# Sequence block on one NeuronCore: last norm's scale, shift and the output bias folded into the projection's weights

**Profile.** How to read it: one execution, slowest core, us unless ns; L and a number is a source line. 1 busy time by engine, 2 the same in 40 slices (tenths; PEclk the granted TensorE clock), 3 DMA queues, 4 the chain that set the end, 5 groups by cost and what they waited for, 6 DMA issues and landing times.

```text
span 953.8 us, 11779 instructions
## 1 busy us (share of the span) xinstructions
PE 837.3 (88%) x3826; PEld 636.4 (67%) x3826; DVE 735.5 (77%) x1884; ACT 432.6 (45%) x741; POOL 262.9 (28%) x302
## 2 busy tenths in 40 slices
PE   4677767677799999999999999999999999998988
PEld 3565445455577777777777777777666666677776
DVE  5678999999878787879878787878888887455542
ACT  4655554555645454546454555555444443411110
POOL 3534544524222222212222222222222223112210
PEclk8789897887899999999999999999999999999999
DMA  7222211221102121112121211111111111121211
GB/s 265 89 67 78 78 55 56 79 77 45 44 23 69 64 67 67 67 67 67 45 68 66 67 67 45 45 45 45 44 45 45 45 45 44 45 89 45 89 66 45
DMA packets 18706, 61.08 MB, mean 64 GB/s; under 512 B 1939, under 2 KB 3030, under 8 KB 18646
## 3 DMA queue, kind: packets, MB, share of 16 engines
q1 hardware_dynamic: 18596, 60.32, 18.3%
q10 hardware_dynamic: 50, 0.01, 0.0%
HBM read 43.55 MB, written 16.78 MB: 63 GB/s over the span
## 4 chain that ended last, share of the span: by engine, by line
PE 47%; DVE 25%; issue 13%; POOL 7%; ACT 6%; POOLq 0%; ACTq 0%; DVEq 0%
PE bank L1119 8%; PE bank L1121 8%; PE bank L1120 8%; DVE shift L854 5%; PE bank L1257 4%; PE bank L1166 4%; ACT normed L556 3%; PE bank L1106 3%; DVE z L1034 3%; DVE bn L844 3%; POOL rstd L440 3%; PE bank L1239 2%; PE bank L1240 2%; PE bank L1099 2%; PE bank L1113 2%
## 5 line engine op out<-in xcount | busy, mean ns | idle before, releaser
L1119 PE MATMUL bank<-w_hi,x_hi 128*128 128x512 f32 x512 | 209.3, 409 | 2.1 <-DVE x_lo L931 2.1
L1121 PE MATMUL bank<-w_hi,x_lo 128*128 128x512 f32 x512 | 201.1, 393 | 0.0
L1120 PE MATMUL bank<-w_lo,x_hi 128*128 128x512 f32 x512 | 200.4, 391 | 0.0
L440 POOL TENSOR_TENSOR rstd<-var,minus_half 128x4 f32<-128x4 f32 x72 | 74.4, 1033 | 380.0 <-DVE var L849 379.9
L675 ACT ACTIVATE ff<-bank,par 128x512 f32<-128x512 f32 x128 | 84.4, 685 | 155.3 <-PE bank L1247 155.3
L1257 PE MATMUL bank<-ff,W2T 128*128 128x512 f32 x256 | 128.5, 601 | 5.8 <-ACT ff L675 5.8
L872 DVE TENSOR_TENSOR xr<-bank,xr 128x512 f32<-128x512 f32 x128 | 85.1, 686 | 48.9 <-PE bank L1121 48.8
L556 ACT ACTIVATE normed<-bank,shift,rstd 128x128 f32<-128x128 f32 x252 | 94.7, 458 | 46.3 <-DVE shift L854 44.0
L426 POOL TENSOR_TENSOR rstd_w<-var_w,minus_half 128x1 f32<-128x1 f32 x64 | 44.8, 700 | 253.7 <-DVE var_w L831 251.5
L1121 PEld LDWEIGHTS bank<-w_hi,x_lo 128*128 128x128 f32 x512 | 96.5, 188 | 21.7
L1119 PEld LDWEIGHTS bank<-w_hi,x_hi 128*128 128x128 f32 x512 | 96.6, 189 | 20.3 <-DVE x_lo L931 2.3
(11 more groups left out here) (136 smaller groups left out, 1388.7 us busy)
## 6 DMA issues: line engine op xcount, KB each, us to landing
xr<-in_L_attn_x_dram SPq DMA_DIRECT2D x36, 512.0 KB, 4.1
out_dram<-xr SPq DMA_DIRECT2D x32, 512.0 KB, 2.9
xin<-in_L_attn_x_dram SPq DMA_DIRECT2D x26, 512.0 KB, 3.3
xr<-in_L_ffn_w_ortho_dram SPq DMA_DIRECT2D x8, 512.0 KB, 3.4
xr<-n_L_ffn_base_packed_dram SPq DMA_DIRECT2D x8, 256.0 KB, 3.7
xr<-in_L_attn_W_dram SPq DMA_DIRECT2D x1, 1024.0 KB, 5.0
z<-in_L_attn_Win_dram SPq DMA_DIRECT2D x1, 512.0 KB, 8.4
normed<-in_L_attn_Wout_dram SPq DMA_DIRECT2D x1, 512.0 KB, 6.6
```

The source lines that it names most:

```text
L440: nc.gpsimd.tensor_tensor(rstd[:, i, :], var[:, i, :], minus_half[:, :], ALU.pow).then_inc(rstd_ready[i], 1)
L1119: mm(ps, hi, w_h, start=first, stop=False)
L1120: mm(ps, hi, w_l, start=False, stop=False)
L1121: return mm(ps, lo, w_h, start=False, stop=last)
```

**Timings so far.**

| | us |
|---|---|
| median of 3 runs | 954.98 (954.61 to 956.2) |
| span of the profiled execution, first to last instruction | 953.8 |
| PE busy (88%) | 837.3 |
| DVE busy (77%) | 735.5 |
| ACT busy (45%) | 432.6 |
| POOL busy (28%) | 262.9 |
| mean granted clock of TensorE, share of full | 0.959 |

**Task.**

```
h   = layernorm(x) @ Win.T + bin                      # 1024 -> 128
4 x: h = h + scl * conv(silu(norm(h) * ln1_w + ln1_b))  # a decaying complex scan
     h = h + W2 @ silu(W1 @ (norm(h) * ln2_w + ln2_b) + b1) + b2   # 128 -> 512 -> 128
x1  = x + (norm(h) * lnl_w + lnl_b) @ Wout.T + bout    # 128 -> 1024
out = x1 + layernorm(x1) @ (dequantised W + w_ortho).T # 1024 -> 1024
```

**Change tried.** A normalised row sums to zero over its 128 features. So the last norm's rows are written as `normed + 1` (ACT with a constant bias 1.0 in place of `lnl_w` and `lnl_b`), and the direction of the ones carries the constants: the projection's weights become L.T @ Wout.T + (1/128) * bout in every row, with L = (ident - 1/128) * lnl_w + lnl_b / 128. PE makes this once at the end of slot -1 (`fold`: two float32 matmuls with 512 columns for each half, in FF0 and FF1); ACT rounds it into `Wout_hi`, and DVE subtracts the low part (`fold_lo`) in slot 0. POOL's 32 additions (L435) and the load of `bout_rows` go away; a one-row load of `bout` comes in slot -3. The core of the diff:

```diff
+    FOLD_AT = -1
 ...
+        if n == FOLD_AT:
+            take(FF0, ("fold", 0))
+            take(FF1, ("fold", 1))
 ...
+        WoutT = h[:, :, :].rearrange("p a t -> p (a t)")
+        bout_row = z[0:1, :, :].rearrange("p a t -> p (a t)")
 ...
@ SP
+                if n == 1 - AHEAD:
+                    for i in range(2):
+                        b, k = TURN["prep", "Win", i]
+                        sp.wait_ge(filled[b], k + 1)
+                    sp.dma_start(bout_row, bout.rearrange("(a v) -> a v", a=1)).then_inc(bout_loaded, 16)
 ...
-                if n == 2 * (LAYERS - 1):
-                    sp.wait_ge(table_step, TABLE_STEPS * (LEVELS - SHARED_LEVELS) * (LAYERS - 1))
-                    sp.dma_start(bout_rows[:, :], bout.rearrange("(a v) -> a v", a=1).to_broadcast([P, V])).then_inc(bout_loaded, 16)
 ...
@ POOL
+            nc.gpsimd.memset(one_row[:, :], 1.0 / P).then_inc(ident_zeroed, 1)
 ...
-            def bias(mid):
-                if mid is not None:
-                    if mid == 0:
-                        pool.wait_ge(bout_loaded, 16)
-                    pool.wait_ge(xr_loaded[mid % 4], 16 * (mid // 4 + 1))
-                    nc.gpsimd.tensor_tensor(xr[:, mid % 4, :], xr[:, mid % 4, :], bout_rows[:, :],
-                                            ALU.add).then_inc(xr_biased, 1)
 ...
-                bias(middle_of(n + 1))
 ...
@ ACT
-                       "Wout": lambda i: Wout_hi[:, i * HALF:(i + 1) * HALF]}
+                       "Wout": lambda i: WoutT[:, i * HALF:(i + 1) * HALF]}
 ...
+            def fold_out(u):
+                b, k = TURN["fold", u]
+                act.wait_ge(filled[b], k + 1)
+                nc.scalar.activation(Wout_hi[:, u * HALF:(u + 1) * HALF], bank[b][:, :],
+                                     ACT.Copy).then_inc(fold_hi_ready, 1)
 ...
-                    nc.scalar.activation(yn[:, :], bank[b][:, :], ACT.Identity, bias=col("lnl_b"),
-                                         scale=col("lnl_w")).then_inc(fin_hi_ready, 1)
+                    nc.scalar.activation(yn[:, :], bank[b][:, :], ACT.Identity, bias=1.0).then_inc(fin_hi_ready, 1)
 ...
                 for i in range(len(PREP.get(n, []))):
                     prep_out(i, n)
+                if n == FOLD_AT:
+                    for u in range(2):
+                        fold_out(u)
 ...
@ DVE
+            def find_fold():
+                b, k = TURN["params", 1]
+                dve.wait_ge(drained[b], k + 1)
+                dve.wait_ge(ident_ready, 1)
+                vv.tensor_scalar(fold_L[:, :], ident[:, :], -1.0 / P, col("lnl_w"), ALU.add,
+                                 ALU.mult).then_inc(fold_step, 1)
+                vv.tensor_scalar(fold_b[:, :], col("lnl_b"), 1.0 / P, None, ALU.mult).then_inc(fold_step, 1)
+                dve.wait_ge(fold_step, 2)
+                vv.tensor_scalar(fold_L[:, :], fold_L[:, :], fold_b[:, :], None, ALU.add).then_inc(fold_ready, 1)
+
+            def fold_lo():
+                for u in range(2):
+                    b, k = TURN["fold", u]
+                    cols = slice(u * HALF, (u + 1) * HALF)
+                    dve.wait_ge(fold_hi_ready, u + 1)
+                    vv.tensor_tensor(Wout_lo[:, cols], bank[b][:, :], Wout_hi[:, cols].bitcast(fp32),
+                                     ALU.subtract).then_inc(drained[b], 1)
 ...
                 if n == -1:
-                    prep_lo(-2)
+                    find_fold()
 ...
                 if mid is not None:
-                    dve.wait_ge(xr_biased, mid + 1)
+                    dve.wait_ge(xr_loaded[mid % 4], 16 * (mid // 4 + 1))
                     residual("Wout", 0, mid)
 ...
                     vv.tensor_scalar(minus_8_scales[:, :], par[:, PAR["scales"]:PAR["scales"] + OT], -8.0, None,
                                      ALU.mult).then_inc(tables_shared, 1)
+                    fold_lo()
 ...
@ PE
+            def fold():
+                pe.wait_ge(fold_ready, 1)
+                pe.wait_ge(bout_loaded, 16)
+                for u in range(2):
+                    drained_of("prep", "Wout", u)
+                for u in range(2):
+                    cols = slice(u * HALF, (u + 1) * HALF)
+                    ps, full = claim("fold", u)
+                    mm(ps[:, :], fold_L[:, :], WoutT[:, cols], start=True, stop=False)
+                    mm(ps[:, :], one_row[:, :], bout_row[:, cols], start=False, stop=True).then_inc(full, 1)
 ...
                 prep(n)
+                if n == FOLD_AT:
+                    fold()
```

More of the change, by code:

```diff
@@ L194, in sequence_block @@
         par = sb("par", [P, NPAR])
-        bout_rows = sb("bout_rows", [P, V])
+        spare = sb("spare", [P, V])
+        fold_L = sb("fold_L", [P, P])
+        fold_b = sb("fold_b", [P, 1])
+        one_row = sb("one_row", [1, P])
         WinT = sb("WinT", [P, K, P])
@@ L295, in sequence_block @@
         xhat_ready = [sem(f"xhat_ready{i}") for i in range(2)]
-        xr_biased = sem("xr_biased")
+        fold_ready, fold_step, fold_hi_ready = sem("fold_ready"), sem("fold_step"), sem("fold_hi_ready")
         x_hi_ready = sem("x_hi_ready")
@@ L304, in front_buffer @@
                 return [xr[:, 0, :], xr[:, 1, :], xr[:, 2, :], xr[:, 3, :], xin[:, 0, :], xin[:, 1, :],
-                        ff[:, :, :].rearrange("p a t -> p (a t)"), bout_rows[:, :]][t]
+                        ff[:, :, :].rearrange("p a t -> p (a t)"), spare[:, :]][t]
             return xin[:, t % 2, :]
@@ L338, in shifts @@
             return sum(i > 0 or not filling(stage) for stage in range(q + 1))
-        SPLIT = [q for n in sorted(PREP) for q in PREP[n] if q[0] in ("W1", "Wout")]
+        SPLIT = [q for n in sorted(PREP) for q in PREP[n] if q[0] == "W1"]
         block = ctx.enter_context(nc.Block())
@@ L417, in _ @@
             nc.gpsimd.memset(two[:, :], 2.0).then_inc(ident_zeroed, 1)
-            pool.wait_ge(ident_zeroed, 3)
+            nc.gpsimd.memset(one_row[:, :], 1.0 / P).then_inc(ident_zeroed, 1)
+            pool.wait_ge(ident_zeroed, 4)
             nc.gpsimd.affine_select(out=ident[:, :], in_=ident[:, :], compare_op=ALU.not_equal, fill=1.0, base=0,
@@ L482, in double_table @@
                 n = 1 << lev
-                parts = [bout_rows[:, i * HALF:i * HALF + 2 * n].rearrange("p (c j) -> p c j", c=2) for i in range(2)]
+                parts = [spare[:, i * HALF:i * HALF + 2 * n].rearrange("p (c j) -> p c j", c=2) for i in range(2)]
                 for i in range(2):
@@ L730, in _ @@
                         act.wait_ge(filled[bw], kw + 1)
-                    nc.scalar.activation(fin_hi[:, g % BATCH, :], bank[b][:, :], ACT.Identity, bias=col("lnl_b"),
-                                         scale=col("lnl_w")).then_inc(drained[b], 1)
+                    nc.scalar.activation(fin_hi[:, g % BATCH, :], bank[b][:, :], ACT.Identity,
+                                         bias=1.0).then_inc(drained[b], 1)
                 for i in range(len(PREP.get(n, []))):
                     prep_out(i, n)
+                if n == FOLD_AT:
+                    for u in range(2):
+                        fold_out(u)
         @block.vector
@@ L895, in prep_lo @@
                         dve.wait_ge(prep_hi_ready, SPLIT.index((what, i)) + 1)
[L896 to L899, removed]
+                        vv.tensor_tensor(W1_lo[:, i, :], bank[b][:, :], W1_hi[:, i, :].bitcast(fp32),
+                                         ALU.subtract).then_inc(drained[b], 1)
[14 more added lines that the diff above has]
+                    vv.tensor_tensor(Wout_lo[:, cols], bank[b][:, :], Wout_hi[:, cols].bitcast(fp32),
+                                     ALU.subtract).then_inc(drained[b], 1)
             def add_mlp(c):
```

**Predicted.** A chain of latencies bounds the first quarter, PE's own work the rest, where only holes can be won. From 954.98 us, removal takes 34.9 and the start adds 10.0, giving 930.1, range 921 to 942.

**After the run.** New time over old: 0.9707, so faster.

The changed kernel takes **927.13 us** (median of 4 runs, 924.65 to 928.55), against 954.80 (953.87 to 956.2) for the kernel before beside it: a ratio of 0.9707, with an interval of 0.9689 to 0.9724, so 28 us faster. The prediction was 930.1, with a range of 921 to 942. The profiled execution took 928.55 us, of which the span is 926.7.

A forecast was written before the change was run, and what follows sets the result against it.

The forecast's parts named there:

- removal: Whole kernel: taking away POOL's 32 additions and what they block gains 34.9 us, bounds 25.4 and 70.
- constant: ACT's last norm: constant bias in place of a column costs nothing, same two activations of one size, hidden under PE.
- start: Slots 0 to 7: front 4 waits for the fold's bank to be drained, costing 10.0 us, bounds 8 and 13.
- What blocks what: Slot ends: POOL's addition, reading SBUF, blocks DVE's two-input L854 between `rstd` and `normed`, 2.35 us against 0.16.
- L854 is long of itself: Rival: the 2.35 us come from something else there, no hole closes, 965.0 us; chance 0.06.
- Slots 12 to 32: Term given for slots 11 to 32: L1106's 22 waits for `normed` close fully, 18.9 us.
- 0.16 us that the tail's rows added to each shown wait: Tiles 29 to 31: the profile understates a hole, 1.59 us for a wait shown as 1.43.
- slack of at least 0.5 us: Slot end: without the addition `normed` would end at 584.55, before PE's last matmul starts at 585.10.
- two small holes near 416 and 453 us: Slots 16 and 17: holes of 0.66 and 0.89 us, 0.16 added to each, which may close only in part.
- The next wait takes over: Rival, slots 11 to 32: something else ends nearly as late, half of 18.9 stays, 939.6 us; chance 0.12.
- Tail: Slots 33 to 39: the addition blocks L836; PE's seven waits for `z` close, 7 x 1.59 = 11.1 us.
- Slots 8 to 11: Additions of slots 8 and 9 taken at 1.0 us, plus slot 10's hole of 2.09 + 0.16.

The follow-up runs named there:

- the fold in the gap: Changed kernel with the fold moved on PE, ACT and DVE, on PE behind front 4, in banks C_TOK and FF1; 918.38 us, ratio 0.9621.
- e4: Changed kernel plus a POOL instruction in the addition's old place that subtracts one scratch row from itself; 950.03 us, ratio 0.9938.
- e8: Changed kernel plus a full-length POOL instruction in the addition's old place, reading two different inputs; 964.74 us, ratio 1.0109.
- e1_no_addition: Kernel before without POOL's 32 additions, DVE waiting for the load of x, nothing folded; 919.88 us, ratio 0.9617.
- repeated trace: The changed kernel, unaltered, run again beside the other kernels; 926.49 us, ratio 0.9706.
- writing dummy: Changed kernel plus two POOL memsets of a scratch row in the addition's old place, which read nothing; 926.54 us, ratio 0.9708.

**Why the prediction was right, and where it missed.**

By ratios, on 954.98: removal -36.6 and constant -1.7 as measured alone, and the whole **-28.0**, which leaves +10.3 for the start. Measured against the fold in the gap the start is 8.1 us (medians) or 9.1 (traces), so that each of the last two terms is known to some 2 us. The prediction had -34.9, 0 and +10.0.

- **What blocks what.** Shown, from both sides: without the addition, and with it moved, `shift` is never long; with a reading dummy the loss comes back, and 0.5 us more of block bring 0.5 us more of loss a slot. The rival that L854 is long of itself (965.0) is out. That the full-length dummy takes 964.74 is no sign for it: that kernel keeps the start's loss and brings back what the removal took.
- **Slots 12 to 32.** The prediction has 18.1 for their waits (21 of 22, at 0.86 each) and 1.65 for the two small holes near 416 and 453 us, 19.75 in all. Measured: 19.0, of which the removal alone brings 17.5 to 17.7 and the constant the rest. The 0.16 us that the tail's rows added to each shown wait was right (0.87 a slot), and the slack of at least 0.5 us is 0.9. What was wrong is that all 22 waits close. In the four slots with ACT's two final writes ahead of `normed`, the slack that the prediction worked out from one slot (rows 4, which holds no such write) isn't there. In slots 18 and 26 the waits, 0.28 us in the kernel before, are as long without the addition. "The next wait takes over" is out as a whole (it stood for half of 18.9), but in these four slots it is what happened.
- **Tail.** 11.1 forecast, 12.2 measured. The first of the seven is 2.2 us, and the others are 1.66 each and not 1.59, since a slot without the blocker is 13.13 us long and not the 13.21 of the last two tiles in rows 6.
- **Slots 8 to 11.** 4.1 forecast (1.0, 2.25 and 0.86), 7.6 measured (5.5 to 8.1 in the other traces without a block), the largest miss among the removal's terms. Two of its stretches, slot 9 and slot 10, in the kernel before and then in the one after (busy us and granted clock):

```profile
223.55:246.45 22.90, 17.55 (x66) 12.75 (x66) 21.90 (x64) 11.16 (x21) 7.67 (x6) 0.78 0.21 69
246.45:270.59 24.14, 18.86 (x82) 15.58 (x83) 19.85 (x52) 10.50 (x18) 6.23 (x5) 0.86 0.00 1
```

```profile
234.87:255.72 20.85, 16.27 (x66) 12.04 (x66) 19.87 (x63) 10.69 (x21) 5.36 (x5) 0.84 0.23 76
255.72:276.50 20.78, 16.17 (x83) 13.32 (x84) 17.66 (x51) 9.87 (x18) 3.90 (x4) 1.00 0.01 2
```

  In slot 9 DVE is the busiest engine (21.90 of 22.90), so its 2 us of standing still counted in full: busy time falls by 2.03, the stretch by 2.05. The stretch holds one addition, that of slot 8 (228.05). I had taken 1.0 for the additions of slots 8 and 9, and the second (250.53) stands ahead of the hole of 2.09 us at 254.19 that the sum priced beside it; so it was counted twice, and the first for too little. In slot 10, PE's busy time falls by 2.7 us for the same matmuls, and its mean clock is 1.00 instead of 0.86: this slot held, besides the hole of 2.09 us, a stretch at the lower of the two clock levels. Whether it does isn't decided by the addition alone. The three traces with a block (the kernel before, `e4`, `e8`) have 0.86, 0.86 and 0.79 there; of the nine without, eight have 1.00 and win 3.3 or 3.4 us, but `e1_no_addition` wins only 1.7:

```profile
243.96:266.40 22.44, 18.67 (x82) 15.18 (x83) 17.72 (x51) 10.31 (x18) 3.91 (x4) 0.85 0.00 1
```

  So up to 1.7 us of this term are the clock's, and what decides it stays open.
- **Start.** 10.0 forecast; 10.25 in slot 4 of the repeated trace, and 8 to 10 at the end by the figures above. The chain was as told: front 4 expected at 47.5, measured 48.19; `normed` 52.30 against 41.69, and hardly anything of it won back before slot 8. The four products took 4.2 us, not 3.8, since the pair with a single row (1.12) is no shorter than the other (1.02); it lay in the wait. Front 4 ran slowly as expected (1.94).
- **The step that failed** is the one that put "ACT's constant bias instead of a column (the same two activations of one size, hidden under PE)" at nothing. Neither half of the reason held. The size was read from the shape, and the operands were overlooked: one activation falls from 0.779 to 0.598 us. And in slots 17, 18, 25 and 26 they aren't hidden under PE, which waits 0.25 to 0.31 us for the `normed` behind them. Of 16 x 0.18 = 2.9 us, about 1.4 came back in slots 12 to 32 by the traces, and 1.7 in all by the ratio. The Trainium skill (ScalarE: Activation LUTs, What ACT_TABLE_LOAD costs) gives each operand that is a column about 93 ns; the trace agrees, 181 ns for two. By that figure of the page, the term would have been, as an estimate, between 0 and 3.0 us.

The misses in removal and constant, 1.7 us each by the ratios, have one sign. That the removal comes out so near is in part luck: the stretch up to slot 11 brought more than forecast, and slots 12 to 32 without the constant 2 us less. The two misses add up, and the forecast is 3 us high by the new median, within its own range of 924 to 938.

**What to carry to other kernels.**

Look in the list of an instruction's durations for a tiny operation whose maximum equals the length of another engine's instruction: that is likely a block. What it costs is its length less the slack behind the tiny operation. Before work is removed or folded away for it, move the big instruction behind the small one; here one wait won all that the removal did. A step that is hidden in most slots is not hidden in the slot where its engine has more to do, so look for the slack in each kind of slot. A folded weight prepared in the start costs the whole wait of whoever needs its bank next, so give it a bank that is free until its drain comes up in the draining engine's order.

**What the runs showed of the hardware.**

- **A one-input operation can be blocked too.** DVE's `var` (one SBUF input and a constant) took 2.19 us instead of 0.17 beside the addition in slot 8 of the kernel before, and 0.78 beside the memset that reads nothing, in the kernel with the writing dummy:

```profile
237.82 0.78 DVE L867 TENSOR_SCALAR var<-mv 128x4 f32<-128x4 f32 x1
237.90 0.70 DVE L872 SCALAR_TENSOR_TENSOR shift<-mv,rstd 128x4 f32<-128x4 f32 x1
...
237.62 1.96 POOL L545 MEMSET spare<- 128x1024 f32 x2
```

  The `shift` behind it seems only to have queued, as both end at 238.60. The Trainium skill (SBUF — State Buffer, Who interferes with whom) counts tensor_scalar among the operations that can enter a mode in which they contend with any GpSimd instruction; the trace agrees, 0.78 against 0.17 us. Not every operation with one input there does it: an `mv<-bn` took its usual 0.15 us beside the addition in the same slot, and a `var_w` of one number a partition its 0.15 beside the memset. By that rule a writing dummy is harmless only as long as no such operation falls beside it, as in all slots but this one.
- **The same buffer twice is cheaper on POOL:** a 128x1024 tensor_tensor of one buffer with itself took 1.89 us, of two buffers 2.39, and a memset of that size 0.95.
- **Runs of one kernel spread by up to 4 us** (924.65 to 928.55), and its traces differ in which stretches of the first 300 us PE has at the lower clock level. A difference of 1 to 2 us in that region, such as slot 10's above, is not to be read from one trace.
- One execution of the 46 in these experiments took 3771 us. Its matmuls of the split products took 1.3 to 1.4 us instead of 0.4; the cause stays open.
